# Channel 1's projections from split fp16 operands in a two-layer tower kernel

**Profile.** One profiled execution on the slowest core, in us unless ns is written; L12 is line 12 of the kernel. 1 busy time (PEld: TensorE's weight loads), 2 busy tenths in 40 slices (PEclk: granted clock), 3 DMA queues, 4 the chain that ended last, 5 costly groups with the idle time before them and its releaser, 6 DMA issues.

```text
span 254.1 us, 5102 instructions; the slowest of 8 cores (240.9 to 254.1 us)
## 1 busy us (share of the span) xinstructions
PE 197.6 (78%) x1972; PEld 101.5 (40%) x1972; DVE 206.9 (81%) x347; ACT 161.2 (63%) x241; POOL 165.5 (65%) x256
## 2 busy tenths in 40 slices
PE   0102037765798999799999999699999999999881
PEld 0001006443553466444544755245444444544440
DVE  4899998999947857857699789969997767989873
ACT  2894636849940367976746594599245888777530
POOL 1868888449908888707858877479886575754400
PEclk9999999988999888888888888758888888888899
DMA  6897895000018940400745056400000000010021
GB/s 94 236 339 289 261 303 194 3 5 3 5 23 212 319 137 0 166 3 0 181 150 168 0 166 113 137 1 3 0 0 3 0 1 0 0 44 0 0 81 43
DMA packets 7654, 23.38 MB, mean 92 GB/s; under 512 B 1600, under 2 KB 1728, under 8 KB 6464
## 3 DMA queue, kind: packets, MB, share of 16 engines
q1 hardware_dynamic: 7632, 23.08, 30.4%
HBM read 19.67 MB, written 1.05 MB: 82 GB/s over the span
## 4 chain that ended last, share of the span: by engine, by line
PE 57%; DVE 16%; ACT 8%; POOL 8%; issue 8%; DMA 2%; SPq 0%; POOLq 0%; DVEq 0%; ACTq 0%
PE ps L929 16%; PE ps L1794 10%; PE ps L1064 4%; PE ps L1085 4%; PE ps L1005 4%; PE ps L1782 3%; PE ps L961 3%; PE ps L1019 2%; PE ps L437 2%; DMA mats<-c_mats 2%; DVE mneg L1294 2%; DVE ps L683 2%; PE ps L1069 2%; DVE w L686 2%; PE ps L993 2%
## 5 line engine op out<-in xcount | busy, mean ns | idle before, releaser
L929 PE MATMUL ps<-wi,xT 128*128 128x512 f32 x80 | 43.3, 690 | 0.7 <-ACT xT L1129 0.7
L1794 PE MATMUL ps<-w,wi 128*128 128x512 f16 x128 | 34.6, 436 | 0.0
L169 ACT ACTIVATE slot<-slot,w_inv 128x2048 f32<-128x2048 f32 x12 | 23.6, 2002 | 7.6 <-DVE w_inv L165 7.6
L1737 POOL TENSOR_TENSOR f_u3b<-f_vb,wi 128x512 f32<-128x512 f32 x15 | 19.3, 1287 | 11.6 <-DVE f_vb L1916 6.9
L929 PEld LDWEIGHTS ps<-wi,xT 128*128 128x128 f32 x80 | 16.4, 218 | 18.2 <-issue 16.9
L1794 PEld LDWEIGHTS ps<-w,wi 128*128 128x128 f16 x128 | 13.7, 109 | 19.3 <-issue 18.4
L408 PE MATMUL ps<-va,mats 128*128 128x256 f32 x16 | 7.3, 563 | 16.6 <-DVE va L654 16.6
L1294 DVE TENSOR_REDUCE mneg<-ps 128x4 f16<-128x1024 f32 x16 | 19.0, 1214 | 0.8 <-PE ps L1019 0.8
L437 PE MATMUL ps<-w 128*32 128x32 f32 x512 | 11.5, 210 | 8.9 <-DVE w L686 4.4
L1170 ACT ACTIVATE PT<-ps 128x1024 f32<-128x1024 f32 x16 | 15.5, 1022 | 2.7 <-PE ps L1085 2.7
L437 PEld LDWEIGHTS ps<-w 128*32 128x32 f32 x512 | 10.4, 120 | 14.1 <-issue 12.0
(11 more groups left out here) (259 smaller groups left out, 564.9 us busy)
## 6 DMA issues: line engine op xcount, KB each, us to landing
slot<-L_ffn_w SPq DMA_DIRECT2D x12, 1024.0 KB, 7.4
wi<-L_attn_W_in SPq DMA_DIRECT2D x4, 768.0 KB, 9.8
f_re<-w SPq DMA_DIRECT2D x4, 288.0 KB, 3.1
f_im<-w SPq DMA_DIRECT2D x4, 288.0 KB, 3.4
wo<-L_attn_W_out SPq DMA_DIRECT2D x1, 1024.0 KB, 7.8
wi<-L_ffn_g SPq DMA_DIRECT2D x1, 1024.0 KB, 9.6
out<-X SPq DMA_DIRECT2D x4, 256.0 KB, 2.0
small<-s4d_c SPq DMA_DIRECT2D x1, 512.0 KB, 5.9
```

Of the source, the lines that this page charges most:

```text
L169: act.activation(self.piece(i), self.piece(i), ACT.Tanh, scale=self.inv[:, w:w + 1]).then_inc(self.squashed, 1)
L929: ins = pe.matmul(ps[:, bank, :], xT[:, k, tok], wi[:, k, cols], start=(k == 0), stop=(k == KD - 1))
L1737: pool.tensor_tensor(u3[:, cols], v[:, cols], g3[:, cols], ALU.mult).then_inc(K["f_u3"], 1)
L1794: ins = pe.matmul(ps[:, 2 * i + j % 2, :], qT[:, t, i, k, :], wT[:, k, 512 * j:512 * j + 512], start=(k == 0), stop=(k == KD - 1))
```

**Old kernel.**

| what | value |
|---|---|
| time, median of 3 | 256.36 us |
| the profiled execution: its time | 255.9 us |
| the profiled execution: span of its slowest core (core 1) | 254.1 us |
| spans of cores 0 and 1, granted TensorE clock | 253.8 and 254.1 us, 0.866 |
| spans of cores 2 to 7, granted TensorE clock | 240.9 to 243.1 us, 0.955 to 0.970 |
| busy on core 1: PE, DVE, ACT, POOL | 78%, 81%, 63%, 65% |
| PE busy in 108 to 138 us of core 1 | 30.0 of 30 us, granted clock 0.81 |
| PE busy in 150 to 180 us of core 1 | 27.4 of 30 us |

**Reference program.**

```python
h = _L0_tok_ref(...)                                   # state-space sequence model: h[16, 256, 512]
h = _layernorm(h + _L0_attn_ref(h, ln_w, ln_b, W_in, W_out))
h = _layernorm(h + _L0_ffn_ref(h, w1, g1, w2, g2, w3, g3))
...
def _L0_attn_ref(X, ...):                              # 16 heads of 32, W_in 512 x 1536
    Xn = (X - mu) * rsqrt(var + 1e-5) * ln_w + ln_b
    Q, K, V = split(Xn @ W_in)
    Q, K = _rope(Q), _rope(K)
    probs = softmax(Q @ K.T / sqrt(32))
    return (probs @ V) @ W_out + X
...
def _ternary_quant(w):                                 # each of w1, w2, w3
    s = mean(abs(w))
    return round(tanh(w / s)) * arctanh(s)
```

**Modification.** Every projection of channel 1 (four for Q and K, two for V) is computed as three fp16 products, high x high, high x low and low x high, in place of one fp32 product. The high parts of W_in are cast by ScalarE in the opening (three [128, 2048] copies), the low parts are subtracted by GpSimd after it (three [128, 2048] subtractions, written over the fp32 weights). Channel 1's normalised input is transposed in the opening, and split likewise. The row maxima use the high parts of Q and K alone, 32 rows instead of 96, with two heads' parts placed in rows 0 to 31 and 64 to 95. The projections move to `j` = 1 to 6, the sum and inversion of w2's mean from `j` = 3 to `j` = 6. The key sums of the last two head groups of channel 0 are done by TensorE (`direct`) and no longer by GpSimd. GpSimd's `arctanh` chain of the first weight is spread: one halving ahead of the opening's rotation, one after the splits, the last with the series at the end of channel 0.

```diff
+        q_high = sb("wi_q_high", [P, KD, D], F16)
+        self.highs = [x.rearrange("p (k f) -> p k f", k=KD) for x in (q_high[:].rearrange("p k f -> p (k f)"), k_place, v_place)]
+        self.lows = [self.columns(n).bitcast(F16).rearrange("p k (f w) -> p k f w", w=2)[:, :, :, 0] for n in range(3)]
+        self.high_done, self.low_done = sem("attn_high"), sem("attn_low")
...
+    def high(self, act, n):
+
+        act.wait_ge(self.loaded, 16 * KD)
+        act.copy(self.highs[n], self.columns(n)).then_inc(self.high_done, 1)
+
+    def low(self, pool, n):
+
+        pool.wait_ge(self.high_done, n + 1)
+        pool.tensor_tensor(self.lows[n], self.columns(n), self.highs[n], ALU.subtract).then_inc(self.low_done, 1)
...
+        halves = self.xT[:].bitcast(F16)
+        self.x_high, self.x_low = ([halves[:, :, 2 * P * t + P * i:2 * P * t + P * (i + 1)] for t in range(TT)] for i in range(2))
+        self.x_whole = [self.xh[:, t, :].rearrange("p (k q) -> p k q", k=KD) for t in range(TT)]
...
-        RING_USES += [(-1, *use) for use in (("E", 2), ("E", 3), ("X", 0), ("X", 1))]
+        RING_USES += [(-1, *use) for use in (("E", 2), ("X", 0), ("E", 3), ("X", 1))]
...
+        HIGH, AGAIN, LOW = (slice(0, 4, 3), slice(0, 6, 5)), (slice(2, 6, 3), slice(1, 5, 3)), (slice(1, 5, 3), slice(2, 4))
+        high_rows = (slice(0, DH), slice(2 * DH, 3 * DH))
+
+        def parts(q, t, which):
+            pairs = (qs, ks)[q][:, t].rearrange("p (j o) s d -> p j (o s) d", o=2)
+            return pairs[:, :, which[q], :]
+
+        def heads_of(t, q):
+            return qk[:, t, q, :].rearrange("p (j o d) -> p j o d", o=2, d=DH)
+
         def low_parts(eng, c, t):
-            for q, (dst, part) in enumerate(((qs, 1), (ks, 2))):
+            for q in range(2):
                 eng.wait_ge(a_hi, 4 * (c + 1) + 2 * t + q + 1)
-                eng.tensor_tensor(dst[:, t, :, part, :], qk[:, t, q, :].rearrange("p (h d) -> p h d", h=HEADS), dst[:, t, :, 0, :],
-                                  ALU.subtract).then_inc(a_lo[t], 1)
-
-        def direct(c):
-
-            return c == B - 1
+                eng.tensor_tensor(parts(q, t, LOW), heads_of(t, q), parts(q, t, HIGH), ALU.subtract).then_inc(a_lo[t], 1)
+
+        def direct(c, g):
+
+            return c == B - 1 or g >= 2
...
+            front.arctanh.start(pool, slice(0, 1))
+            front.arctanh.halve(pool, slice(0, 1))
             first_norm.inverse_deviation(pool, 0, 1)
 
             rotate(pool, Ring(-1), 0, a_rope[0], 0)
-            low_parts(pool, -1, 0)
             for t in range(TT):
                 first_norm.inverse_deviation(pool, 1, t)
-            front.arctanh.start(pool, slice(0, 1))
+            low_parts(pool, -1, 0)
+
+            def x_low(t):
+                pool.wait_ge(a_xhi, t + 1)
+                pool.tensor_tensor(first_tile.x_low[t], first_tile.x_whole[t], first_tile.x_high[t], ALU.subtract).then_inc(a_xlo, 1)
+
+            _, s, m = Ring(-1).of("E", 2)
+            pool.wait_ge(ring_full[s], m + 1)
+            attn.low(pool, 0)
+            x_low(0)
+            _, s, m = Ring(-1).of("E", 3)
+            pool.wait_ge(ring_full[s], m + 1)
+            attn.low(pool, 1)
+            pool.wait_ge(a_v, TT)
+            attn.low(pool, 2)
+            x_low(1)
             front.arctanh.halve(pool, slice(0, 1))
...
-                if c == 0:
-                    for _ in range(Arctanh.HALVINGS - 1):
-                        front.arctanh.halve(pool, first)
-                    front.arctanh.series(pool, first)
...
-                if not direct(c):
-                    for g in range(4):
+                for g in range(4):
+                    if not direct(c, g):
                         sum_keys(g)
                 if c == 1:
                     front.arctanh.halve(pool, third)
                 if c == 0:
+                    front.arctanh.halve(pool, first)
+                    front.arctanh.series(pool, first)
                     front.arctanh.start(pool, second)
                     front.arctanh.halve(pool, second)
...
+            def project_whole(bank, t, n):
 
                 tok, cols = slice(t * P, (t + 1) * P), slice(n * D, (n + 1) * D)
+                for k in range(KD):
+                    ins = pe.matmul(ps[:, bank, :], xT[:, k, tok], wi[:, k, cols], start=(k == 0), stop=(k == KD - 1))
+                return ins
+
+            def project_parts(bank, t, n, ks):
+
+                pe.wait_ge(attn.low_done, n + 1)
+                pe.wait_ge(a_xlo, t + 1)
+                x_high, x_low, w_high, w_low = first_tile.x_high[t], first_tile.x_low[t], attn.highs[n], attn.lows[n]
                 for k in ks:
-                    ins = pe.matmul(ps[:, bank, :], xT[:, k, tok], wi[:, k, cols], start=(k == 0), stop=(k == KD - 1))
+                    pe.matmul(ps[:, bank, :], x_high[:, k, :], w_high[:, k, :], start=(k == 0), stop=False)
+                    pe.matmul(ps[:, bank, :], x_high[:, k, :], w_low[:, k, :], start=False, stop=False)
+                    ins = pe.matmul(ps[:, bank, :], x_low[:, k, :], w_high[:, k, :], start=False, stop=(k == KD - 1))
                 return ins
...
-                ins = project(bank, t, n, ks)
+                ins = project_whole(bank, t, n) if r.c < 0 else project_parts(bank, t, n, ks)
...
                 project_qk(r, 2)
+                transpose_x(r, 1, 0)
                 project_qk(r, 3)
                 for i in range(4):
                     stacks(-1, i)
                 values(1)
                 for i in range(4, STACKS):
                     stacks(-1, i)
+                transpose_x(r, 1, 1)
...
-                        ins = pe.matmul(ps[:, 2 * (j % 2) + h // 2, (h % 2) * S:(h % 2) * S + S],
-                                        QT[0:KM, hh, q0:q0 + P], KT[0:KM, hh, :], start=True, stop=True)
+                        rows = high_rows[h % 2]
+                        ins = pe.matmul(ps[:, 2 * (j % 2) + h % 2, (h // 2) * S:(h // 2) * S + S],
+                                        QT[rows, hh, q0:q0 + P], KT[rows, hh, :], start=True, stop=True)
                     ins.then_inc(a_max, 1)
-                    if c == 0 and j == 1:
-                        transpose_x(Ring(-1), 1, 0)
-                    if c == 0 and j == 2:
-                        transpose_x(Ring(-1), 1, 1)
                     if prev:
                         output(*divmod(j, KD))
-                    if nxt and j in (3, 5, 7):
-                        project_qk(r, j // 2 - 1)
-
-                    if c == 0 and j == 3:
+                    if nxt and 1 <= j <= 6:
+                        project_qk(r, (j - 1) // 2, (0, 1) if j % 2 else (2, 3))
+
+                    if c == 0 and j == 6:
                         weights.sum_partitions(pe, 1)
...
-                    project_qk(r, 3, (0, 1))
+                    project_qk(r, 3, (0, 1, 2))
...
-                    project_qk(r, 3, (2, 3))
+                    project_qk(r, 3, (3,))
...
+                    ins = act.activation(first_tile.x_whole[t][:, k, :], ps[:, bank, k * P:(k + 1) * P], ACT.Identity,
                                          scale=ln[:, 0, k:k + 1], bias=ln[:, 1, k:k + 1])
                 ins.then_inc(ring_free[s], 1)
+                act.wait_ge(ring_free[s], n + 1)
+                act.wait_ge(a_v, t + 1)
+                act.copy(first_tile.x_high[t], first_tile.x_whole[t]).then_inc(a_xhi, 1)
...
+                    if q == 0:
+                        attn.high(act, 0)
+                        act.wait_ge(*steps_done)
+                attn.high(act, 1)
+                attn.high(act, 2)
                 for t in range(TT):
                     high(-1, t)
                     high_again(t)
+                    if t == 0:
+                        weights.sum_abs(act, 1, 0)
+                        x_out(Ring(-1), 0)
                     for i in STACKS_OF_ACT[3 * t:3 * t + 3]:
                         stack_out(-1, i)
 
...
-                    for i in range(2):
-                        weights.sum_abs(act, 1, i)
-                    x_out(Ring(-1), 0)
-                    for i in range(2, weights.QUARTERS):
+                    x_out(Ring(-1), 1)
+                    for i in range(1, weights.QUARTERS):
                         weights.sum_abs(act, 1, i)
                     for i in range(weights.QUARTERS):
                         weights.squash(act, 1, i)
...
+                first_norm.normalise(dve, 1, 0, xh[:, 0, :])
+                qk_out(r, 2)
+                first_norm.normalise(dve, 1, 1, xh[:, 1, :])
                 weights.round(dve, 0, 2)
-                qk_out(r, 2)
-                for t in range(TT):
-                    first_norm.normalise(dve, 1, t, xh[:, t, :])
                 qk_out(r, 3)
...
-                    dve.tensor_reduce(mneg[:, j % 2, 4 * (j // 2):4 * (j // 2) + 4],
-                                      ps[:, PAIRS[j % 2], :].rearrange("p b (h k) -> p (b h) k", h=2), AX.X, ALU.max,
```

(47 more changed lines are left out.)

**After the run.** New time over old: 1.0273, so slower.

The changed kernel takes 263.46 us (median of 4 runs, 263.24 to 263.89) against 256.58 us for the kernel before on the same chip (median of 4, 256.05 to 256.81): the ratio is 1.0273, 95% interval 1.0251 to 1.0296. It is 6.9 us slower, where 0.7 us faster was forecast.

What follows compares the result with a forecast made beforehand. TensorE was taken to bound channel 0 on the slowest core. Exponentials 3 to 4 us later, minus shorter TensorE work, held by GpSimd, gave likeliest 0.7 us earlier: 255.7 us, range 252.6 to 258.6.

Steps and rivals of the forecast that it cites:

- TensorE's saving in channel 0: Channel 0: six cheaper projections save about 7 us, row maxima 2 more, direct key sums give back 1.3; about 7.5 less.
- VectorE held up in the opening by the subtractions: Opening: GpSimd subtracts low parts while VectorE rotates the second tile; rotation ends 4 us later, channel 0 starts about 4 later.
- Its case for a slower kernel: Opening's contention and longer GpSimd chain add up, saved TensorE work all becomes waits: 258.5 us; slower had chance 0.36.
- Channel 0's exponentials 3 to 4 us later: Channel 0 on ScalarE: later opening and w2's mean inverted after the seventh maximum; exponentials start 3 to 4 us later.
- the late mean of the second weight: Channel 0: w2's mean inverted after the seventh maximum, not fourth; squashes of 7.69 us precede exponentials, starting about 3 us later.
- TensorE's shorter work wins back part behind the exponentials: Channel 0, behind the exponentials: shorter TensorE work is subtracted from their 3 to 4 us delay; no separate size given.
- GpSimd's longer arctanh chain keeps channel 1's inverse deviation from coming earlier: End of channel 0: halving and series add about 7.5 us against 3.14 slack; inverse deviation at 167.50 can't move much earlier.

**Why the prediction was wrong.**

The main cause of the measured outcome: GpSimd's three subtractions of 128x2048, put beside VectorE's normalise and rotation in the opening (the stage in which channel 0 is projected, rotated and transposed), kept VectorE standing until each of them ended. This delayed TensorE's last transposes of the opening from 97.11 to 105.14 us. With the subtractions cut to 8 elements, and TensorE's work the same in number and size, these transposes came at 97.80 and the kernel took 254.74 us instead of 263.46. With the subtractions made in eight pieces of the same total it took 256.91 us.

- **TensorE's saving in channel 0, sized at about 7.5 us: a little smaller.** By the starts of the groups a projection takes 3.2 us instead of 4.2, so six save 6.3 us where about 7 was forecast; the forecast had read 4.38 us, the length of the record, which overlaps the next group. The row maxima were sized at 2 us and give 1.3 (0.36 instead of 0.52 us for four matmuls, eight times). The key sums made by TensorE give back 1.0 us (1.17 instead of 0.65 us, twice), where 1.3 was forecast. That makes 6.6 us.
- **VectorE held up in the opening by the subtractions, sized at 4 us: this is the step that failed.** The contention was named, but its cost was 7.3 us. The forecast read a rotation step's 1.49 us beside key sums, against 0.42 alone, as the slowdown to expect. It was the time until the running GpSimd instruction ended. In the kernel before, that step started at 128.14 and ended at 129.63 us, 0.3 us behind this key sum, which ended at 129.35:

```profile
127.65 1.70 POOL L878 TENSOR_TENSOR key_sums<-PT 128x512 f32<-128x512 f32 x1
```

Beside subtractions of 4 to 5 us, two rotation steps of 0.69 us took 3.75 and 4.43 us. The forecast also passed over the normalise of the second tile, which took 4.18 instead of 0.54 us. Its case for a slower kernel, 258.5 us, still had the hold-up too small.

- **Channel 0's exponentials 3 to 4 us later, by the opening and by the late mean of the second weight: the sum was too small.** They came 8.1 us later. The opening gave it all; with the subtractions cut to 8 elements they came 0.3 us earlier than in the kernel before. Inside channel 0 the late mean and the cheaper projections cancel. With the subtractions cut and that mean inverted after the fifth row maximum instead of the seventh, a further 3.4 us fell away, to 251.34 us. That is the gain of the slowest cores, whose granted clock was about 0.85. In the one run where two cores had about 0.96, they were only about 1 us faster than such cores with the late mean.
- **TensorE's shorter work wins back part behind the exponentials: it did not.** From channel 0's first exponential to channel 1's first row maximum, 25.6 us passed before and 25.6 after. An estimate from the starts of TensorE's groups in that stretch, with low-clock groups counted at their length at 0.81: the projections took 4.2 us less, and it was spent on the lower clock (2.4 us), the key sums on TensorE (1.0 us) and a longer wait for ScalarE (0.7 us). The forecast left the clock out: it was 0.51 from 133 to 139 us, where the kernel before had 0.81.
- **GpSimd's longer arctanh chain keeps channel 1's inverse deviation from coming earlier: not in the changed kernel.** There the chain had 2.43 us to spare, and the point came 8.1 us later for the opening's sake. In the variant that took 251.34 us it came at 162.52, 5.0 us earlier than before the change, and there the chain had no slack left. So the limit lay some 5 us off, and a gain beyond that would have met it.

The Trainium skill, "GPSIMD Engine Reference", section "Key points", says that the engine shares its SBUF interfaces with VectorE and contends with VectorE instructions in a 2-port mode or with two SBUF inputs. The trace agrees for two SBUF inputs: rotation steps of that kind took 3.75 and 4.43 us. A one-input fp32 normalise from SBUF stood still as well (4.18 us), which fits the other kind, though no row shows in which mode it ran. "VectorE: DVE Perf Modes" of the Trainium skill, section "Why PSUM operands drop a tier", says that the 2-port mode needs both SBUF read ports, which an operand in PSUM excludes. The trace agrees: a copy from PSUM took 0.68 us in the middle of a 5.05 us subtraction.

**What to carry to other kernels.**

Before moving elementwise work to GpSimd, list the VectorE instructions that will run beside it. Charge each one of the kinds that stood still here (fp32 from SBUF to SBUF, with one tensor input or two) with up to the full length of one GpSimd instruction, not with a percentage. If the work must stand there, cut it into short pieces, which cost 1.7 to 2.2 us of GpSimd time per subtraction here and saved 6.5 us of the kernel.

Work taken off the busiest engine is worth only as much as the next engine in the order allows: check what moved later with it (here the weight's mean, 3.4 us on the slowest cores), since the waits that it leaves on TensorE can also cost clock.

**What the runs showed of the hardware.**

- The hold-up goes both ways. The second 128x2048 subtraction took 5.05 us against 4.08 for the first; VectorE's 128x2048 rounding, 2.17 us at 91.04, ended at 93.21, 1.1 us into it. With the subtractions in eight pieces, the shortest piece took 0.67 us, and the one beside VectorE's rounding of 1.69 us took 1.65.
- With the subtractions in pieces, VectorE's instructions of 0.42 to 0.69 us took 0.2 to 0.5 us longer. The one exception, 1.38 instead of 0.42 us, stood beside a whole GpSimd instruction of 1.60 us.
- A 4-matmul group of 32 rows each, with the heads in two row ranges, still takes 0.36 us against 0.52 us for 96 rows in one range: clearly less, not half.
- TensorE's granted clock was about 0.55 for some microseconds after it had stood for 7.21 us, and also, with the subtractions cut, after it had been busy for 4.08 of 8 us.
